# A five-step graph recurrence: state updates reordered, combinations moved from GpSimd to VectorE

### Which function is being tuned?

```python
for _ in range(5):
    a_in  = Af @ (state @ in_W.T + in_b)
    a_out = Af.T @ (state @ out_W.T + out_b)
    a = concat([a_in, a_out, state])
    r = sigmoid(a @ r_W.T + r_b)
    z = sigmoid(a @ z_W.T + z_b)
    h_hat = tanh(concat([a_in, a_out, r * state]) @ h_W.T + h_b)
    state = (1.0 - z) * state + z * h_hat
out = tanh(state @ o1_W.T + o1_b) @ o2_W.T + o2_b
```

### Which lines change?

On VectorE the update of chunk 1 stands right behind that of chunk 0, before the second pair's gates; the combinations are made by VectorE, between its other operations; ScalarE takes the high halves in a matching order; and the DMA queue turns combinations 2 and 3 before it waits for chunk 2's state.

```diff
@@ SyncE's queue
                     elif c == 2:
-                        turn_state(0, back_in[2])
                         turn_mix(2, SR[:, 1, 0:4], back_in[2])
                         turn_mix(3, SR[:, 2, 0:4], back_in[3])
+                        state_made()
+                        turn_state(0, back_in[2])
                         turn_mix(4, HN[:, 8:12, :, P:2 * P], back_in[3])
@@ GpSimd
-            for step in range(STEPS - 1):
-                gates_mixed(step)
@@ ScalarE, gates_scalar
                     rs_high(p, 0)
                     if p:
+                        new_high(1)
+                    sigmoid(p, 0, 1)
+                    if p:
                         mix_high(0)
-                    sigmoid(p, 0, 1)
                     sigmoid(p, 0, 2)
 ...
                     hidden_set(2 * p)
-                    if p == 0:
+                    if p:
+                        mix_high(1, 2)
+                    else:
                         hidden_set(1)
                     for i in range(4):
                         sigmoid(p, 1, i)
                     if p:
-                        new_high(1)
-                        mix_high(1, 2)
+                        mix_high(3)
                     else:
                         tanh(0)
                         tanh(1)
                 tanh(2)
                 new_high(2)
-                mix_high(3)
@@ VectorE, gates_vector: the new order (pair 0 up to its last bias is as before)
+                update_begin(0)
+                update_begin(1)
+                products_added(1, 0)
+                bias(1, 0, 0)
+                reset(1, 0)
+                update_low(0)
+                products_added(1, 1)
+                mixed((mix_three, 0, 0))
+                update_low(1)
+                bias(1, 0, 1)
+                reset_low(1, 0)
+                bias(1, 0, 2)
+                reset(1, 1)
+                mixed(None, 0)
+                bias(1, 0, 3)
+                reset_low(1, 1)
+                reset(1, 2)
+                reset(1, 3)
+                mixed((mix_one, 1, 1))
+                mixed((mix_two, 2, 1))
+                reset_low(1, 2)
+                bias(1, 1, 0)
+                reset_low(1, 3)
+                mixed(None, 1, 2)
+                mixed((mix_four, 3, 1))
+                for i in range(1, 4):
+                    bias(1, 1, i)
+                mixed(None, 3)
+                update_begin(2)
+                update_low(2)
+                mixed((mix_three, 4, 2))
                 if step == STEPS - 1:
                     output_low(0)
+                mixed(None, 4)
                 update_begin(3)
+                mixed((mix_one, 5, 3))
+                mixed((mix_two, 6, 3))
                 update_low(3)
+                mixed(None, 5)
+                mixed((mix_four, 7, 3), 6, 7)
```

More of the change, by code:

```diff
@@ L408, in _, with state_made @@
                 for c in range(NC):
-                    sp.wait_ge(new_hi, step * (K * NC) + K * (c + 1))
-                    sp.wait_ge(new_lo, step * (K * NC) + K * (c + 1))
+                    def state_made():
+                        sp.wait_ge(new_hi, step * (K * NC) + K * (c + 1))
+                        sp.wait_ge(new_lo, step * (K * NC) + K * (c + 1))
                     def turn_state(k, done):
@@ L501, in _ @@
             g.memset(NROW[:, :], 0.0).then_inc(bn_zero, 1)
[L503 to L561, removed]
@@ L2057, in update_low, with slot_free @@
                                         HT[:, 0, k2, c * CH:(c + 1) * CH], ALU.subtract).then_inc(new_lo, 1)
[L2059 to L2086, removed]
+                def slot_free(n, slot):
+                    sync(mix_f, (step + 2) * 8 + n)
+                    before = max([m for m in range(n) if MIX_SLOT[m] == slot] + [-1]) + 1 + (step + 2) * 8
+                    sync(mix_hi, before)
+                    sync(mix_lo, before)
@@ new lines, in mix_low, with mix_three @@
+                def mix_low(n):
+                    sync(mix_hi, (step + 2) * 8 + n + 1)
+                    v.tensor_tensor(CT[n][:, 1, :], CF[:, MIX_SLOT[n], :], CT[n][:, 0, :], ALU.subtract)\
+                        .then_inc(mix_lo, 1)
+                def mix_three(n, c):
+                    sync(new_f, step * (K * NC) + K * (c + 1))
+                    slot_free(n, MIX_SLOT[n])
+                    v.tensor_tensor(CF[:, MIX_SLOT[n], :], state(0, c), state(1, c), ALU.subtract).then_inc(mix_f, 1)
@@ new lines, in mix_one, with mix_two, mix_four @@
+                def mix_one(n, c):
+                    sync(new_f, step * (K * NC) + K * (c + 1))
+                    slot_free(n, 0)
+                    v.tensor_tensor(CF[:, 0, :], state(1, c - 1), state(1, c), ALU.add).then_inc(mix_f, 1)
+                def mix_two(n, c):
+                    sync(mix_f, (step + 2) * 8 + n)
+                    slot_free(n, 1)
+                    v.tensor_tensor(CF[:, 1, :], CF[:, 0, :], state(0, c - 1), ALU.subtract).then_inc(mix_f, 1)
+                def mix_four(n, c):
+                    sync(mix_f, (step + 2) * 8 + n)
+                    slot_free(n, 0)
+                    v.tensor_tensor(CF[:, 0, :], state(0, c), CF[:, 1, :], ALU.subtract).then_inc(mix_f, 1)
@@ new lines, in mixed @@
+                def mixed(made, *split):
+                    if step < STEPS - 1:
+                        if made:
+                            made[0](*made[1:])
+                        for n in split:
+                            mix_low(n)
+                products_added(0, 0)
+                bias(0, 0, 0)
+                reset(0, 0)
+                products_added(0, 1)
+                bias(0, 0, 1)
+                reset_low(0, 0)
+                bias(0, 0, 2)
+                reset(0, 1)
@@ new lines, in gates_vector @@
+                bias(0, 0, 3)
+                reset_low(0, 1)
+                reset(0, 2)
+                reset(0, 3)
+                reset_low(0, 2)
+                bias(0, 1, 0)
+                reset_low(0, 3)
+                for i in range(1, 4):
+                    bias(0, 1, i)
+                update_begin(0)
[5 more added lines that the diff above has]
+                products_added(1, 1)
```

### What did one profiled run look like?

The page is one execution under the profiler, slowest core; times in us unless marked ns, Lnnn a source line. Parts: engine busy times, 40 slices in busy tenths (PEclk is TensorE's granted clock), DMA queues, the critical chain, the costliest instruction groups (busy, mean ns, idle before and its releaser), DMA issues.

```text
span 1041.9 us, 17492 instructions
## 1 busy us (share of the span) xinstructions
PE 988.1 (95%) x7129; PEld 581.4 (56%) x7129; DVE 731.3 (70%) x1194; ACT 571.3 (55%) x822; POOL 116.6 (11%) x116
## 2 busy tenths in 40 slices
PE   3979999999999999999998999989998999989998
PEld 2628999999954754744443444434443444434445
DVE  5797999999989682597768155833776265814686
ACT  5578799999561351483655236522554254513554
POOL 4021100000000000000005200340016000420000
PEclk9999999999999999999999999999999999999999
DMA  8920112221140030041012300240014200242002
GB/s 155 107 85 2 43 46 79 80 86 57 56 79 5 6 77 1 5 98 61 1 21 53 69 1 1 47 91 6 1 21 82 41 1 16 53 74 81 1 1 81
DMA packets 106889, 48.66 MB, mean 47 GB/s; under 512 B 90037, under 2 KB 103738, under 8 KB 105786
## 3 DMA queue, kind: packets, MB, share of 16 engines
q1 hardware_dynamic: 103738, 43.36, 16.7%
q0 software_dynamic: 2304, 4.20, 4.1%
q10 hardware_dynamic: 768, 0.00, 0.0%
HBM read 34.88 MB, written 4.26 MB: 38 GB/s over the span
## 4 chain that ended last, share of the span: by engine, by line
PE 56%; DVE 20%; ACT 6%; issue 4%; SPq 1%; DMA 1%; POOL 1%; DVEq 0%; ACTq 0%; POOLq 0%
PE ps L934 17%; PE ps L654 11%; PE ps L899 7%; PE ps L926 6%; PE ps L705 4%; PE ps L838 4%; DVE arena L1686 3%; PE ps L908 2%; DVE arena L1673 2%; DVE ps L2019 2%; DVE arena L2046 2%; DVE arena L2056 1%; PE ps L795 1%; DVE arena L2034 1%; DVE arena L1618 1%
## 5 line engine op out<-in xcount | busy, mean ns | idle before, releaser
L934 PE MATMUL ps<-arena 128*128 128x512 fp8e4 x1120 | 251.3, 386 | 17.0 <-DMA arena<-arena 14.5
L934 PEld LDWEIGHTS ps<-arena 128*128 128x128 f16 x1120 | 110.3, 99 | 156.3 <-DMA arena<-arena 18.3
L1248 ACT ACTIVATE arena<-arena 128x2048 fp8e4<-128x2048 f32 x96 | 184.1, 1988 | 7.9 <-PE ps L838 6.6
L899 PE MATMUL ps<-arena 128*128 128x512 f16 x720 | 170.1, 379 | 1.0 <-ACT ps L1362 1.0
L838 PE MATMUL ps<-arena 128*128 128x132 f16 x2048 | 125.4, 221 | 4.4 <-DVE arena L1618 4.1
L838 PEld LDWEIGHTS ps<-arena 128*128 128x128 fp8e4 x2048 | 119.7, 98 | 6.5 <-issue 3.4
L899 PEld LDWEIGHTS ps<-arena 128*128 128x128 f16 x720 | 70.1, 98 | 87.0 <-issue 3.2
L654 PE MATMUL ps<-arena 128*128 128x512 fp8e4 x512 | 110.8, 379 | 0.0
L1977 DVE SCALAR_TENSOR_TENSOR arena<-ps,arena 128x512 f16<-128x512 f32 x40 | 26.7, 687 | 106.7 <-ACT arena L1509 106.3
L926 PE MATMUL ps<-arena 128*128 128x512 f16 x420 | 100.4, 379 | 0.0
L1686 DVE TENSOR_TENSOR arena<-arena 128x512 int32<-128x512 int32 x128 | 88.2, 715 | 0.0
(11 more groups left out here) (177 smaller groups left out, 1238.5 us busy)
## 6 DMA issues: line engine op xcount, KB each, us to landing
arena<-source_scores SPq DMA_DIRECT2D x8, 1024.0 KB, 4.7
arena<-in_adj_t POOLq DMA_DIRECT2D x16, 256.0 KB, 20.4
arena<-arena SPq DMA_TRANSPOSE x160, 2.5
arena<-in_x SPq DMA_DIRECT2D x2, 1024.0 KB, 7.3
residual<-arena SPq DMA_DIRECT2D x1, 2048.0 KB, 7.7
arena<-residual SPq DMA_DIRECT2D x1, 2048.0 KB, 8.1
out<-arena SPq DMA_DIRECT2D x8, 256.0 KB, 2.1
arena<-in_l_r_t SPq DMA_DIRECT2D x3, 256.0 KB, 6.7
```

The source lines that it names most:

```text
L899: mm = t_.matmul(PS[:, bank, :], WQG[gate][:, a, k, k2 * P:(k2 + 1) * P], QT[:, b, k, c * CH:(c + 1) * CH], start=False, stop=(last and k ...
L934: mm = t_.matmul(PS[:, bank, :], left(i, s), right(i), start=(first and i == i0 and s == 0), stop=(i == i1 - 1 and s == 1), skip_group_che ...
L1248: a_.activation(MS[:, n % NM, :], SBC[h % 2], ACT.Relu, scale=BIG, bias=BIGS[:, h, t:t + 1], saturate=False).then_inc(y_act, 1)
```

### How long did it take before?

| | before |
|---|---|
| measured, median of 3 | 1042.71 us (1042.19 to 1042.92) |
| profiled execution: time, span | 1043.76 us, 1041.9 us |
| TensorE matmul busy | 988.1 us, 95% of the span |
| VectorE busy | 731.3 us, 70% |
| ScalarE busy | 571.3 us, 55% |
| GpSimd busy | 116.6 us, 11% |
| mean granted clock of TensorE | 0.992 |

### What was expected?

The prediction took TensorE to bound the kernel, standing still only at seams between steps where the change acts: 1042.7 - 21.7 (14.5 us of waits, 7.2 us of clock) + 6.4 = 1027.4 us, range 1019 to 1036.

### Faster or slower?

The kernel now needs 1.8% less time.

The changed kernel takes 1024.06 us (1023.72 to 1024.17, four runs) against 1042.69 us in the same series: ratio 0.9821, interval 0.9804 to 0.9838, so about 18.6 us are gone. The profiled execution took 1024.14 us, with a span of 1022.1 us.

The account below looks back on a forecast made before the run.

Parts of the forecast that it names:

- 14.5 us of waiting at the seams between steps removed: At the seams between steps: TensorE's waits for transposes, 14.5 us in 540 to 1042 us, would all go.
- 7.2 us of clock won back: At four seams: granted clock of 0.91 over about 20 us loses 1.8 us each, estimated from one seam.
- 6.4 us paid in a new wait: Earlier in the step: a TensorE stall of about 1.6 us in four steps, 6.4 us.
- The step that failed: At the seam: combinations 2 and 3 turned first, GpSimd out, chunk 2's state turned by about 680, ahead of 683.
- GpSimd beside VectorE: Before the seam: chunk 2's low half took VectorE 3.36 us beside GpSimd.
- The price: Before the third reset's low half: six more VectorE operations at 0.68 us, 4.1 us, stall TensorE about 1.6 us per step.
- a slack of 2.1 us: Between the third reset's low half, ended at 659.62, and chunk 2's hidden products, begun near 661.7: 2.1 us.
- moved work: On VectorE before the third reset's low half: some moved work would compensate part of the added operations, no size given.

### Why was the prediction right, and for which reason?

**The size.** The prediction gave 1027 us, within 1019 to 1036, as the sum of 14.5 us of waiting at the seams between steps removed, 7.2 us of clock won back, and 6.4 us paid in a new wait. Measured were 1024.06 us. The traces give the same terms: the wait of TensorE for transposes fell from 14.5 us to none, the neighbour sums' matmuls from 251.3 to 243.7 us (7.6 us), and a new wait of 5.7 us came. Two smaller terms were missed: a wait of 1.47 us in the output part of the last step, which is gone, and four of about 0.25 us for ScalarE's bias fills. Together that is 14.5 + 7.6 + 1.5 + 1.0 - 5.7 = 18.9 us. The measured times differ by 18.6 us, and the two profiled spans, from which the terms are read, by 19.8 us, so 0.9 us between the spans has no term.

**The main cause.** The seam closed because chunk 1's state, updated right behind chunk 0's, is turned some 10 us earlier against TensorE's work, so that the one DMA queue is empty when chunk 2's state comes. A transpose takes that queue about 1.3 us. Chunk 1's four used to begin 13.9 us before TensorE asked for chunk 2's state and combination 2, and those two stood behind them and combination 1 in the queue. With nothing but a wait added that holds chunk 1's transposes back to about where they used to begin, the changed kernel had 14.2 us of waits for transposes again and took 1046.41 us, though chunk 2's state was made as early as in the change. So the early turning is needed.

The early update has a second effect. In the kernel before, the queue had stood idle for 2.05 us when chunk 2's state came: there this state was the last to be ready, and the queue's own backlog lay close behind it. The early update moved both. Counted from the start of the first half of product 1 in the next step, chunk 2's state began to be turned 12.3 us behind in the kernel before, 8.7 us behind with the early update alone, and 7.5 us behind in the changed kernel. Whether the early turning would have closed the seam without the earlier state, no run shows.

**The step that failed: the reason given.** The prediction said that the seam would close because combinations 2 and 3 are turned ahead of chunk 2's state and because GpSimd no longer slows VectorE. The two together are not enough: the kernel with chunk 1's transposes held back has both, and waited 14.2 us. The queue's order put alone into the kernel before gave 1043.69 us, ratio 1.0006 with an interval of 0.9996 to 1.0016: the order filled a gap of 2 us in the queue, put as much new work in front of chunk 2's state, and TensorE's wait for transposes stayed at 14.7 us. The changed kernel with the combinations given back to GpSimd took 1025.15 us, ratio 0.9825 against 0.9821, so it wasn't needed that GpSimd is out. The early update without the other two took 1034.17 us, ratio 0.9911, with the seams' wait down to 7.7 us and the clock at 1.00 in them. On top of the early update the queue's order is worth 9 us with the combinations on GpSimd (1034.17 to 1025.15 us) and about 4 us with them on VectorE (1028.49 us with the old order), as it lets the combinations use time in which the queue would stand idle for chunk 2's state, 8.4 us in the seam that was read. The prediction named the early update almost only as a cost. Its number was right as it took the whole wait as removed, and that was true for another reason: in this term it was lucky.

**GpSimd beside VectorE.** That the two hinder each other was read rightly: the low half of chunk 2's state took 3.36 us for two operations beside GpSimd and 1.29 us alone. With the combinations back on GpSimd this returned, and yet the time did not, as chunk 2's state still came before TensorE asked. It weighs only where the margin is thin: with the queue's old order and the early update, the kernel took 1034.17 us with GpSimd (0.9911) and 1028.49 us with VectorE (0.9858). The Trainium skill, "SBUF — State Buffer", section "SBUF: two separate sides", calls the port pair that both use an exclusive lock, held for a whole instruction, not a shared bandwidth; the trace agrees so far as the two operations took 3.36 us beside GpSimd, more than twice their 1.29 us alone, which an even share of a bandwidth would not explain; the lock itself no run here shows.

**The price.** The prediction put it at 1.6 us per step, from six operations of VectorE (4.1 us) ahead of the third reset's low half less a slack of 2.1 us, and less 0.4 us for moved work that it took from no row; measured were 1.4 us. With two of those operations moved behind it, the wait fell from 5.7 to 2.9 us in all and the time to 1021.53 us. So the named cause holds for half of it. In the rest TensorE waits for ScalarE, which fills the banks for the hidden products only behind its sigmoids and high halves. In that chain ScalarE and VectorE wait for each other, so the other operations that VectorE was given may have a part in it; no run separates them. The prediction had not seen that second limit.

**What stays open.** The combinations on VectorE without the early update weren't tried, with or without the new order of the queue; the kernel with chunk 1's transposes held back comes nearest. Nor was the early update split into VectorE's and ScalarE's share of it, or into the earlier start of the queue and the earlier state of chunk 2.

### What carries over to other kernels?

When TensorE waits for the last of several transfers in one queue, look at when the queue began and how long it stood idle, before changing the order in it. Here the new order gained nothing where the queue had a break of 2 us, and 9 us where the early update had made the break 8.4 us. The update that was moved was not the one that the wait named: TensorE waited for chunk 2's state, and the change that the rest needed was to turn chunk 1's 10 us earlier. And a term of a sum can come out right for a reason that is wrong: undoing one part at a time showed which part carried the gain.

### What did the runs show of the hardware?

- The granted clock fell to 0.91 in stretches of 20 us with a wait of 2.8, 3.2 or 3.8 us at the seam, and matmuls of 379 ns ran up to 634 ns long; in the changed kernel, with waits of 1.4 us before the hidden products, it stayed at 1.00 in every stretch from 560 us on, and so it did in the kernel with the early update alone, whose longest wait at a seam was 1.9 us. In these kernels, shortening the seams' waits won back the clock as well.
- Transposes of one queue follow each other at about 1.3 us each (5.38 us for four, 7.75 us for six), also when they have long been ready: chunk 1's four took 5.37 us when held back for 9.1 us.
- GpSimd's operations on SBUF stretched pairs of VectorE's operations that ran beside them from 1.29 us to between 2.24 and 3.47 us, those of scalar_tensor_tensor as well as tensor_tensor.
